# State-space stage of a two-layer network: pairs of states on half the partitions, decay through two PSUM banks

**Trace summary.** One profiled execution on the slowest core, in us unless ns is written; L12 is line 12 of the kernel. 1 busy time (PEld: TensorE's weight loads), 2 busy tenths in 40 slices (PEclk: granted clock), 3 DMA queues, 4 the chain that ended last, 5 costly groups with the idle time before them and its releaser, 6 DMA issues. The chain is left out here.

```text
span 3317.5 us, 33475 instructions
## 1 busy us (share of the span) xinstructions
PE 2682.7 (81%) x10168; PEld 1332.2 (40%) x10168; DVE 2057.7 (62%) x2761; ACT 1275.5 (38%) x2148; POOL 1228.3 (37%) x725
## 2 busy tenths in 40 slices
PE   5788888988259999947787888888888663899994
PEld 3233343433235555523333343433343232455552
DVE  2677777776332222215989889898989974222224
ACT  1354444455122222225545454555545423222221
POOL 2112222211225555502534444443434642455552
PEclk7799999899669999968999999999999896899997
DMA  4433123330441111120000000000000005311114
GB/s 86 55 46 46 33 39 46 46 45 14 178 164 45 43 44 45 40 85 19 0 19 7 19 7 19 25 0 25 1 7 7 0 18 214 141 44 45 45 43 170
DMA packets 95709, 163.90 MB, mean 49 GB/s; under 512 B 14804, under 2 KB 64852, under 8 KB 93396
## 3 DMA queue, kind: packets, MB, share of 16 engines
q1 hardware_dynamic: 67320, 111.74, 14.0%
q0 software_dynamic: 13632, 37.24, 3.6%
q10 hardware_dynamic: 14592, 12.85, 1.2%
HBM read 96.78 MB, written 39.58 MB: 41 GB/s over the span
## 5 line engine op out<-in xcount | busy, mean ns | idle before, releaser
L863 POOL TENSOR_TENSOR mamba_drive<-mamba_dtx,mamba_b_bc 128x1280 f32<-128x1280 f32 x128 | 461.1, 3602 | 681.5 <-ACT mamba_b_bc L953 656.4
L989 DVE TENSOR_TENSOR_SCAN mamba_state<-mamba_decay,mamba_drive 128x2048 f32<-128x2048 f32 x128 | 574.9, 4492 | 71.2 <-POOL mamba_drive L863 39.1
L1674 PE MATMUL moe_h<-moe_w_all,moe_xs_t 128*128 x1136 | 538.1, 597 | 0.0
L1176 PE MATMUL mamba_ya<-mamba_state,mamba_ident 128*128 128x512 f32 x1024 | 483.1, 616 | 0.9 <-PEq L63 0.9
L450 DVE TENSOR_REDUCE att_negmax<-att_ring 128x1 f32<-128x512 f32 x512 | 346.3, 687 | 159.7 <-PE att_ring L578 147.6
L398 ACT ACTIVATE att_probs<-att_st 128x512 f32<-128x512 f32 x512 | 288.4, 598 | 245.9 <-PE att_st L603 126.6
L945 ACT ACTIVATE mamba_decay<-mamba_padded,mamba_a_neg 128x511 f32<-128x511 f32 x512 | 327.4, 712 | 142.6 <-DVE mamba_state L989 142.1
L1604 POOL TENSOR_TENSOR moe_hid<-moe_up,moe_sil 128x512 f32<-128x512 f32 x142 | 179.1, 1261 | 343.0 <-issue 314.6
L1176 PEld LDWEIGHTS mamba_ya<-mamba_state,mamba_ident 128*128 128x128 f32 x1024 | 202.8, 198 | 233.2 <-issue 226.0
L995 DVE TENSOR_TENSOR mamba_state<-mamba_state,mamba_cb 128x2048 f32<-128x2048 f32 x128 | 289.5, 2262 | 10.0 <-PE mamba_cb L1103 10.0
L1691 PE MATMUL moe_opx<-moe_w_all,moe_hid_t 128*128 x1136 | 282.2, 391 | 1.5 <-ACT moe_hid_t L1624 1.5
(11 more groups left out here) (238 smaller groups left out, 3696.7 us busy)
## 6 DMA issues: line engine op xcount, KB each, us to landing
moe_w_all<-in_w_all SPq DMA_DIRECT2D x16, 1536.0 KB, 18.6
att_q<-att_part SPq DMA_DIRECT2D x48, 256.0 KB, 8.8
att_k<-att_part SPq DMA_DIRECT2D x48, 256.0 KB, 8.0
moe_b_all<-in_b_all SPq DMA_DIRECT2D x16, 640.0 KB, 20.7
moe_x_rows<-x_rows SPq DMA_DIRECT2D x8, 1024.0 KB, 9.4
normed_rows<-moe_w_all ACTq DMA_DIRECT2D x8, 1024.0 KB, 14.2
mamba_expert_rows<-pair_rows SPq DMA_DIRECT2D x16, 512.0 KB, 4.4
moe_pair<-pair_rows SPq DMA_DIRECT2D x8, 1024.0 KB, 14.1
```

The source lines that it names most:

```text
L863: nc.gpsimd.tensor_tensor(drive[:, m % 2, :, 0:TP], source["dtx"][:, :, 0:TP], over_blocks(b_bc[:, m % 2, :], TP), ALU.mult).then_inc(t["d ...
L989: nc.vector.tensor_tensor_scan(flat(state[:, n % NSLOT, :, :]), flat(decay[:, n % 2, :, :]), flat(drive[:, n % 2, :, :]), 0.0, ALU.mult, A ...
L1176: last = nc.tensor.matmul(ya_banks[i], ident[:, :], state[:, n % NSLOT, i, :], start=False, stop=end_group)
L1674: last = nc.tensor.matmul(out[:, i % 2, :], xs_t[:, i % 2, c, :], w_all[:, bass.ds(e * WE + at + c * HID, HID)], start=(c == 0), stop=(c = ...
```

**Old kernel.**

| what | value |
|---|---|
| time, median of 3 runs | 3317.69 us (3316.79 to 3320.9) |
| the profiled execution's own time, and its span | 3319.26 us, 3317.5 us |
| busy over the span: PE, DVE, ACT, POOL | 81%, 62%, 38%, 37% |
| one steady phase, 1893.4 to 2043.7 us: PE, DVE, ACT, POOL busy | 127.6, 136.6, 79.2, 64.0 us |
| granted TensorE clock in that phase | 0.94 |
| one TENSOR_TENSOR 128x2048 on DVE outside the loop (three in a phase) | 2.28 to 2.29 us |
| five operations of DVE that split B and C (a phase) | 2.89 us |
| one 128x2048 activation (Silu, Exp, Ln), one table load on ACT | 1.91 us, 1.28 us |
| drive by GpSimd, 128x1280: shortest, median, longest | 2.88, 2.92, 6.93 us |

**Task.**

```python
xn = (x - mu) * rsqrt(var + LN_EPS) * ln_g + ln_b
x_b, z = split(xn @ w_in, 2)
x_b = silu(causal_conv4(x_b, conv_w) + conv_b)
A = -exp(A_log)                                   # [512, 16]
B_mat, C_mat = split(x_b @ w_xproj, 2)            # [L, 16] each
dt = softplus(x_b @ w_dt + b_dt)                  # [L, 512]
def step(h, ins):                                 # h: [B, 512, 16]
    dt_t, B_t, C_t, x_t = ins
    h = exp(dt_t[:, :, None] * A[None]) * h + dt_t[:, :, None] * B_t[:, None, :] * x_t[:, :, None]
    return h, einsum('bdn,bn->bd', h, C_t)
y = scan(step) + D * x_b
return (y * silu(z)) @ w_out + residual
```

**Change tried.** A unit of the loop is now a pair of states on half of the channels: partitions 0 to 63 hold state 2p, partitions 64 to 127 state 2p+1, of the same 64 channels in 4 blocks (again 16 units of 128x2048 a phase). dt and dt*x are copied into that layout by eight transfers of 64 partitions each per phase. Decay goes into two PSUM banks of one block each, and each block is its own scan; the read-out is done in two halves. GpSimd makes the whole drive, and takes over the two products of the softplus and of dt*x and the split of C from VectorE. B is stored to DRAM and loaded with a broadcast instead of spread by TensorE and copied by ScalarE. TensorE adds a pair with a 128x64 folding matrix onto two halves of the output partitions. One PSUM bank (pp), instead of two, is left for all preparation matmuls in a phase that scans: TensorE fills it (`fill`), ScalarE empties it (`take`) at fixed places between its decays. The residual is parked in the output tensor in DRAM. Lines taken out are left out here; the kernel above shows them.

```diff
+        NP = NS // 2
+        U, HS, SLOTS = NS, P // 2, 2 * NS
+        NSLOT = 4
+        ident, fold2 = sb("ident", [P, P], F32), sb("fold2", [P, HS], F32)
...
+        pick = sb("pick", [96, NP, P], BF16)
...
+        soft = expert_rows[:, :, :, :].rearrange("p k q d -> p (k q d)").rearrange("p (c s) -> p c s", c=IC)
...
+        padded, xb = sb("padded", [P, IC, KC - 1 + S], F32), sb("xb", [P, IC, S], F32)
+        dt = padded[:, :, KC - 1:]
...
+        rows = [{"zs": sb(f"zs{k}", [P, IC, S], F32),
+                 "dt2": sb(f"dt2_{k}", [P, 2, IC, S], F32), "dtx2": sb(f"dtx2_{k}", [P, 2, IC, S], F32),
+                 "bc": sb(f"bc{k}", [96, S], BF16), "b_d": b_rows_d[k]} for k in range(2)]
+        b_bc = sb("b_bc", [P, 2, S], F32)
+        drive = sb("drive", [P, 2, IC, S], F32)
...
+        ya, decay, cb, pp = pb("ya", [P, IC, S]), pb("decay", [P, 2, S]), pb("cb", [P, S]), pb("pp", [P, S])
...
+            uses = ["T0", "T1", "I0", "I1", "I2", "I3", "C0", "C1", "C2", "C3", "D0", "D1", "D2", "D3"] if prologue else []
+            uses += ["O0", "O1"] if epilogue else []
+            uses += ["X", "Z0", "Z1", "Z2", "Z3"] if prologue else []
+            banks = [pp[:, :]] if core else [pp[:, :], cb[:, :]]
+            turn = {name: i for i, name in enumerate(uses)}
...
+                    def load_b(p):
+                        source = cur if p < NP else other
+                        if core and p > 2:
+                            sp.wait_ge(t["drive_ready"], drives_to(2 * p - 3))
+                        for k in range(2):
+                            sp.dma_start(b_bc[k * HS:k * HS + HS, p % 2, :], source["b_d"][2 * (p % NP) + k].partition_broadcast(HS)
+                                         ).then_inc(b_loaded[p % 2], 16)
+                    def spread(dst, src, ready, loaded):
+                        sp.wait_ge(ready, 2)
+                        for h in range(2):
+                            for k in range(2):
+                                sp.dma_start(dst[k * HS:k * HS + HS, h, :, :], src[h * HS:h * HS + HS, :, :]).then_inc(loaded, 16)
...
                     def make_drive(m):
+                        source = cur if m < U else other
+                        p = m // 2
+                        if m == U:
+                            pool.wait_ge(t["dtx_loaded"], 64)
+                        if p > 1 or not core:
+                            pool.wait_ge(b_loaded[p % 2], 32 * (p // 2 if core else 1))
                         if core:
+                            pool.wait_ge(t["scan_done"], IC * (m - 1))
+                        nc.gpsimd.tensor_tensor(drive[:, m % 2, :, :], unit_of(source["dtx2"], m), over_blocks(b_bc[:, p % 2, :]),
...
+                    def add_soft(i):
+                        half = slice(2 * i, 2 * i + 2)
+                        if i == 0:
+                            pool.wait_ge(t["ln_ready"], 1)
+                        nc.gpsimd.tensor_tensor(dt[:, half, :], dt[:, half, :], soft[:, half, :], ALU.add).then_inc(t["dt_ready"], 1)
+                    def weigh(i):
+                        half = slice(2 * i, 2 * i + 2)
+                        pool.wait_ge(t["dt_ready"], i + 1)
+                        nc.gpsimd.tensor_tensor(soft[:, half, :], dt[:, half, :], xb[:, half, :], ALU.mult).then_inc(t["dtx_ready"], 1)
...
                             make_rstd(rstd2, 2)
+                        if prologue and m in (11, 12):
+                            add_soft(m - 11)
+                        if prologue and m in (12, 13):
+                            weigh(m - 12)
+                        if prologue and m in (14, 15):
+                            split_b_c(m - 14)
...
+                    def take(name):
+                        act.wait_ge(t["pp_filled"], turn[name] + 1)
+                        kind, i = name[0], int(name[1]) if name[1:] else 0
+                        if kind == "T":
+                            last = nc.scalar.copy(x_t[:, i, :], bank(name))
+                        if kind == "I":
+                            last = nc.scalar.activation(padded[:, i, KC - 1:], bank(name), ACT.Identity, bias=b_in[:, i:i + 1])
+                        if kind == "C":
+                            last = nc.scalar.activation(xb[:, i, :], bank(name), ACT.Identity, bias=cols["conv_b"][:, i:i + 1])
+                        if kind == "D":
+                            if i == 0 and ahead:
+                                act.wait_ge(t["rows_used"], 2)
+                            nc.scalar.activation(dt[:, i, :], bank(name), ACT.Relu, bias=cols["b_dt"][:, i:i + 1])
+                            last = nc.scalar.activation(soft[:, i, :], bank(name), ACT.Abs, bias=cols["b_dt"][:, i:i + 1])
+                        if kind == "X":
+                            last = nc.scalar.copy(xd[:, :], bank(name)[0:96, :])
+                        if kind == "Z":
+                            last = nc.scalar.activation(other["zs"][:, i, :], bank(name), ACT.Identity, bias=b_in[:, IC + i:IC + i + 1])
...
+                    def make_decay(k):
+                        m, i = k // IC, k % IC
+                        source = cur if m < U else other
+                        if k == IC * U:
+                            act.wait_ge(t["dt_loaded"], 64)
+                        if core:
+                            act.wait_ge(t["scan_done"], k - 1)
+                        nc.scalar.activation(decay[:, k % 2, :], source["dt2"][:, m % 2, i, :], ACT.Exp,
+                                             scale=a_neg[:, m % 2, i, m // 2 % NP:m // 2 % NP + 1]).then_inc(t["decay_ready"], 1)
...
+                    takes = {3: "T0", 4: "T1", 6: "I0", 9: "I1", 12: "I2", 14: "I3", 17: "C0", 21: "C1", 24: "C2", 27: "C3",
+                             33: "D0", 36: "D1", 39: "D2", 42: "D3", 53: "X", 55: "Z0", 57: "Z1", 59: "Z2", 61: "Z3"}
...
+                        if prologue and k in takes:
+                            take(takes[k])
+                        if prologue and k == 28:
+                            silu_x()
+                        if prologue and k == 43:
+                            exp_soft()
+                        if prologue and k == 45:
+                            ln_soft()
+                        if core and k == 49:
+                            gate_activation()
+                        if ahead and k == 62:
                             normalise()
+                        if ahead and k == 63:
+                            make_base()
...
+                    def scan(n, half):
+                        for i in (2 * half, 2 * half + 1):
+                            k = IC * n + i
+                            if k >= 2:
+                                dve.wait_ge(t["decay_ready"], pieces_to(k))
+                            if i == 0 and n >= 2:
+                                dve.wait_ge(t["drive_ready"], drives_to(n))
+                            if i == 0 and n >= (NSLOT - 2 if epilogue else NSLOT):
+                                dve.wait_ge(t["sum_done"], (n - NSLOT) // 2 + 1 + epilogue)
+                            nc.vector.tensor_tensor_scan(state[:, n % NSLOT, i, :], decay[:, k % 2, :], drive[:, n % 2, i, :],
+                                                         0.0, ALU.mult, ALU.add).then_inc(t["scan_done"], 1)
+                    def read_out(n, half):
+                        blocks = slice(2 * half, 2 * half + 2)
+                        dve.wait_ge(t["scan_done"], IC * n + 2 * half + 2)
+                        dve.wait_ge(t["c_done"], n // 2 + 1)
+                        nc.vector.tensor_tensor(state[:, n % NSLOT, blocks, :], state[:, n % NSLOT, blocks, :],
+                                                cb[:, :].rearrange("p (a s) -> p a s", a=1).broadcast_to([P, 2, S]),
                                                 ALU.mult).then_inc(t["read_ready"], 1)
...
+                    for s in range(SLOTS):
+                        n, half = s // 2, s % 2
+                        if core and n + 1 < U:
+                            scan(n + 1, half)
                         if core:
...
+                    def spread_c(p):
+                        if p:
+                            pe.wait_ge(t["read_ready"], 4 * p)
+                        nc.tensor.matmul(cb[:, :], pick[:, p, :], cur["bc"][:, :], start=True, stop=True).then_inc(t["c_done"], 1)
+                    def add_pair(p, end_group):
+                        for i in range(IC):
+                            for h in range(2):
+                                last = nc.tensor.matmul(ya[h * HS:h * HS + HS, i, :], fold2[:, :], state[:, (2 * p + h) % NSLOT, i, :],
+                                                        start=False, stop=end_group)
+                        last.then_inc(t["sum_done"], 1)
+                    def fill(name):
+                        kind, i = name[0], int(name[1]) if name[1:] else 0
+                        at = turn[name]
+                        if at >= len(banks):
```

(100 more changed lines are left out.)

368 lines of the change are left out of this document (125 added, 243 removed).

**Forecast.** VectorE was taken to set the pace, with new waits eating its savings: seven phases lose 140 us, the opening loses 15, the last scan gains 20, giving about 3450 us, range 3240 to 3550 us.

**Effect.** Change in run time: +2.5%.

The changed kernel takes 3401.44 us (median of 4 runs, 3399.68 to 3410.58) against 3318.92 us for the kernel before on the same chip: ratio 1.0253, 95% interval 1.0235 to 1.0270. It is slower by 82.5 us. The profiled execution, the longest of the four, has a span of 3408.6 us (before: 3317.5 us).

The account below looks back on a forecast made before the run.

Parts of the forecast that it names:

- VectorE's work: State loop: drive (15 us a phase), softplus products and split of B and C (7.5 us) go, leaving about 120 us.
- The stops: VectorE stands still 6 to 9 us at each of I2, C1, D1 and X, 30 us a phase.
- The reason given for them: Decay only two blocks ahead instead of up to eight, with ScalarE stopping its decays to take preparation results.
- Activations and late drives: Between decays, table loads and 128x2048 activations cost about 10 us more a phase; late drives on GpSimd 4 us.
- The sum: A preparing phase takes about 171 us, 20 us more than before; the whole kernel about 3450 us.
- the boundary with the silu product's wait: At the phase's boundary, some 7 us on top of about 120 us of VectorE work.
- The seven preparing phases: Seven phases that scan and prepare, each 20 us longer than before, give 140 us.
- the last scanning phase: The last scan, without preparation, gains 20 us.
- the opening: The opening phase without a scan loses about 15 us to transfers.

**Why the prediction was right.**

**The main cause** of the 82.5 us is the order of the three programs: fills of the single preparation bank queued behind the pair sum (the addition of a pair of states) on TensorE, with ScalarE's takes (the instructions that empty the bank) ahead of the decays that VectorE's scan needs. Waiting for decay costs VectorE 238.2 us over the stage, against 3.5 us before. Moving three of those fills (I2, C1 and D1, named below) ahead of the pair sum, nothing else, took the kernel from 3401.4 to 3298.2 us, below the kernel before (3320.4 us beside it). That a second preparation bank, as before the change, would do the same was not run.

**VectorE's work.** Forecast: the 0.95 us of drive and the softplus and split work go, about 120 us a phase stay. Measured 118.7 us, from 136.6. The step held, but not by its own sum: 136.6 less 15 and 7.5, plus 0.1 us for each of 16 units, is 116 us. The rest is in the start-to-start times: a scan and a read-out of 128x2048 took 6.51 us before; four short scans and two half read-outs, 3.36 us for each half, take 6.72 us, 3.4 us a phase more, and each drive that went had taken 0.87 us and not 0.95.

**The stops.** Forecast: four stops where TensorE fills the bank behind the pair sum, for I2 (a block of the input projection), C1 (of the convolution), D1 (of the dt projection) and X (the projection that gives B and C), 6 to 9 us each, 30 us a phase. Measured 8.81, 5.39, 11.47 and 5.37 us, 31.0 together. Place and sum were right, the terms inside less so; that they cancelled is in part luck. The pair sum was put at 3.6 us on condition that the strips overlap; they do (16 matmul instructions of 64 columns' width in 3.65 us at full clock, where 8 of full width took 3.60 us), but at I2, C1 and D1, after idle time of TensorE, it ran at a granted clock of 0.55 to 0.70 and took 6.10, 5.12 and 6.45 us; at X it kept the full clock and took 3.65 us. With the output projection's fill ahead of X, 5.41 us instead of 3.72, the lower clock makes about 8 of the 31.0 us, an estimate from these times. The Trainium skill (TensorE: Matmul & The Clock Gate, Part 3) states that small matmuls at different tile positions of the array run concurrently. The trace agrees, here for fp32 and two strips of 64 columns. Every fill was put at 3.60 us; that of I2 has two matmuls and took 1.98 us. X does not wait for the read-out alone: the output projection's fill stands ahead of the pair sum there and ended 2.1 us after the read-out. The forecast also overlooked VectorE's own work standing in front of two stops, such as 2 us of norm statistics before the second.

**The reason given for them.** Forecast: decay is only two blocks ahead instead of up to eight. That step failed: with decay in four PSUM banks instead of two every stop had the same length (8.86, 5.41, 11.47, 5.38 us) and the time was 3410.7 us. The take stands at a fixed place in ScalarE's program, and no decay behind it can be made before TensorE's fill; that sets the limit, not the buffers.

**Activations and late drives.** Forecast 10 us a phase for whole-tile activations with their table loads, and 4 us for late drives (a power of 5.15 us and the softplus products on GpSimd). The gaps read 2.6 us behind activations and 4.8 us behind drives, but the drive gap of 2.3 us would have been a wait for the activations without the late drive: the next scan waits until 2118.36 us for a decay that ScalarE makes after Silu. So about 4.9 us are the activations' and 2.5 us the drives', an estimate from these gaps. The two drive gaps of 1.2 and 1.3 us stand behind the softplus products, as forecast; that of 2.3 us stands behind the second power in GpSimd's program, which waits 7 us for VectorE's norm step. The 5.15 us for a power was misread: it takes 1.01 to 1.04 us in every phase of the changed kernel, and was held up before by a scan that started 0.08 us earlier and ended 0.8 us before it (timeline of the kernel before):

```profile
1893.31 4.42 DVE L989 TENSOR_TENSOR_SCAN mamba_state<-mamba_decay,mamba_drive 128x2048 f32<-128x2048 f32 x1
```

**The sum.** Forecast 171 us a preparing phase, 20 more than before; measured 161.6 us, 11 more. The largest part of the difference are the activations (about 5 us less than forecast); the boundary with the silu product's wait took 5.4 instead of 7 us, the late drives 1.5 and VectorE's work 1.3 less, the stops 1.0 more. The seven preparing phases lost 72.9 us instead of 140, the last scanning phase gained 8.3 us instead of 20, the opening lost 19.7 instead of 15. So the time came 49 us below the 3450 us forecast, and the way and the range were right. Why the last phase gained so little stays open.

**What to carry to other kernels.**

When in-order engines serve each other in a loop, write down for each step the last item ahead of it in its own queue, on every engine of the ring; a stop is set by those places, and more buffers do not help where a take stands between two items of the same program. Test it by moving an item ahead of a long one: it adds no work, and three such moves gave 103 us here. The repair has a mirror: a fill that waits for a late take blocks what stands behind it, and a stop that goes can uncover a wait that it hid (with X and the gate taken four blocks later, the kernel with the early fills lost 42 us), so fill and take have to be moved together. A long duration in a profile may be a wait for a port, so the shortest instance of the same instruction prices it.

**What the runs showed of the hardware.**

- A scan with both inputs in SBUF and a GpSimd instruction that reads SBUF held each other up for their whole length: with decay moved to SBUF a 1.2 us block scan that started 0.9 us into a 4.5 us drive took 4.69 us, and in the kernel before a 1.0 us power took 5.15 us behind a 4.42 us scan. With decay in PSUM all 512 block scans kept to 1.19 to 1.23 us and all 128 drives to 4.49 to 4.56 us. The same two decay buffers in SBUF instead of PSUM cost 316 us. The Trainium skill (SBUF — State Buffer, "SBUF: two separate sides") calls the port pair that the two engines share an exclusive lock, taken for the whole instruction by whichever starts first, a GpSimd instruction or a VectorE instruction with two SBUF inputs against a GpSimd one that reads SBUF. The trace agrees.
- Cutting a scan of 128x2048 into four of 128x512 that read decay from PSUM costs almost nothing: the next instruction follows 4.34 us after the start of the long one, and 2.25 us after the start of two short ones, so 4.50 us for four.
- TensorE, with less to do than before (108.5 us a phase instead of 127.6), paused for 3 to 10 us ahead of six of the pair sums of the phase, was granted 0.55 to 0.70 of its clock in them and took 1.5 to 2.9 us longer; two sums without such a pause ran at full clock in 3.65 us. The length of the pause does not order them: behind 10.07 us of idle time the sum took 5.12 us, behind 2.88 us it took 6.50. Three of the slow sums stand just where VectorE came to wait for what is behind them.
